# A Mamba and mixture-of-experts layer: decays and C in PSUM, one buffer for w, state and product, three banks for the experts

## The diff under test

Decays go into PSUM, a ring of four banks in chunk 0 and of two in chunk 1. ScalarE writes chunk 0's and chunk 1's first two there directly; the other 14 of chunk 1 it first computes into SBUF (`aside`) and copies into the ring later (`bring`). C of chunk 1 is spread by TensorE into PSUM as chunk 0's is, and its eight loads by DMA are gone. w, state and product of a state share one of eight slots of SBUF, each written over the one before. Chunk 1's first 12 products are added one by one by GpSimd to a `chain` that starts from D times xc; TensorE sums the chain and the last four products, and VectorE adds none. The experts' gates and ups go round three banks. The taps come as one row, spread by TensorE; the feed-forward block's relu and other evacuations of PSUM move from VectorE to ScalarE; GpSimd and the DMA queue get tables of places, and all tables are new. The core of the diff:

```diff
-    DA_RING, W_RING, H_RING, HC_RING, STAGE_RING, B_RING, C_RING = 14, 6, 3, 4, 3, 4, 4
+    SLOTS, STAGE_RING, B_RING = 8, 3, 4
+    DIRECT, CHAIN = 2, 12
...
+        def slot(g):
+            return slots[:, g % SLOTS, :]
+        def gate_bank(g):
+            return ps_e[2 * g % 3]
+        def up_bank(g):
+            return ps_e[(2 * g + 1) % 3]
+        def decay(g):
+            return ps_d[g % 4] if g < NS else ps_d[g % 2]
...
+            def aside(n):
+                exps(NS + n, dA[:, n - DIRECT, :, :], dA_stored)
+            def bring(n):
+                act.wait_ge(dA_stored, n - DIRECT + 1)
+                act.wait_ge(zeroed, 4)
+                act.wait_ge(scanned, steps(NS + n - 2))
+                fn(decay(NS + n)[:, :], dA[:, n - DIRECT, :, :].rearrange("p t l -> p (t l)"), ACT.Copy).then_inc(dA_ready, 1)
...
-                nc.vector.tensor_tensor_scan(h[:, g % H_RING, :], dA[:, g % DA_RING, :, :].rearrange("p t l -> p (t l)"),
-                                             w[:, g % W_RING, :], 0.0, ALU.mult, ALU.add).then_inc(scanned, 1)
+                nc.vector.tensor_tensor_scan(slot(g)[:, at], decay(g)[:, at], slot(g)[:, at], 0.0,
+                                             ALU.mult, ALU.add).then_inc(scanned, 1)
...
-                tt(both(slot(c, n)), both(h[:, g % H_RING, :]), twice(c_pair[:, tile(n % 2)]), ALU.mult).then_inc(read_out, 1)
+                    tt(both(slot(g)), both(slot(g)), twice(bank[:, tile(n % 2)]), ALU.mult).then_inc(read_out, 1)
...
-            def add_quad(r):
...
+            def add(n):
+                if n == 0:
+                    pool.wait_ge(dx_ready, 1)
+                else:
+                    pool.wait_ge(chained, n)
+                pool.wait_ge(read_out, steps(NS + n))
+                tt(chain[:, :], chain[:, :], slot(NS + n), ALU.add).then_inc(chained, 1)
...
+            def sum_last(n):
+                pe.wait_ge(read_out, steps(NS + n))
+                mm(ps_y[:, :], ident[:, :], slot(NS + n), start=False, stop=n == NS - 1).then_inc(y_summed, 1)
```

More of the change, by code:

```diff
@@ L31 @@
 PACKED = _at
[L37 to L41, removed]
[7 rows of a table removed]
[L49 to L59, removed]
+PE_AT = {"c 2": -39.4, "c 3": -39, "z 1": -36.4, "c 4": -34.7, "x_proj 1": -34.6, "dt_proj 1": -34, "c 5": -31.7,
[4 rows of a table added]
+         "turn_y": 19.8}
+DVE_AT = {"split_bc 1": -36.7, "dt_x 1": -33.3, "scan 0": -8.6, "scan 1": -7.03, "read 0": -7, "read 1": -6.4,
[6 rows of a table added]
+ACT_AT = {"split_hi 1": -34.5, "scale_x": -29.5, "aside 2": -26.5, "aside 3": -25.5, "aside 4": -24.5,
[6 rows of a table added]
+          "split_down 1": 10, "split_down 2": 11, "split_down 3": 12, "turned_h": 13, "relu 0": 13.6, "relu 1": 13.7,
+          "relu 2": 14.8, "relu 3": 14.9, "high_x": 15.5, "split_down 4": 15.7, "split_down 5": 16,
+          "split_down 6": 17, "take_sum": 17.1, "split_down 7": 18}
+POOL_AT = {"w 1": -54, "w 2": -48.3, "w 3": -47.5, "w 4": -47.2, "w 5": -47.1, "split_lo 0": -47.0003, "w 6": -47,
[10 rows of a table added]
+SP_AT = {"store_bc 0": 2.3, "b 2": 3.6, "down 0": 3.64, "b 3": 4.4, "down 1": 4.44, "b 4": 5, "b 5": 5.4,
[4 rows of a table added]
 def placed(table, start, end):
@@ L300, in _ @@
                 load_expert(e)
[L301 to L319, removed]
+            for name, numbers in placed(SP_AT, 0, 99):
+                if name == "expert":
+                    load_expert(*numbers)
+                if name == "down":
+                    load_down(*numbers)
+                if name == "store_bc":
+                    store_bc(*numbers)
+                if name == "b":
+                    load_b(*divmod(numbers[0], NQ))
+                if name == "tail_weights":
+                    sp.dma_start(wout_sb[:, :, :], wout.rearrange("(t p) n -> p t n", p=P)).then_inc(tailw_loaded, DMA)
+                    sp.dma_start(w1_sb[:, :], w1).then_inc(tailw_loaded, DMA)
+                    sp.dma_start(w2_sb[:, :, :], w2.rearrange("(k p) n -> p k n", p=P)).then_inc(tailw_loaded, DMA)
             for c in range(NCH):
@@ L341, in turn1, with conv @@
+            def turn1(c, dst):
                 pe.wait_ge(ln_done[0], c + 1)
                 pe.wait_ge(ident_made, 1)
-                turn(0, c, ps_g[c], xn[:, c, :, :].rearrange("p j d -> p (j d)"))
-            def conv(c, t):
-                if t == 0:
-                    pe.wait_ge(xnT_ready, c + 1)
-                since(pe, xc_ready, NT * (c - 1) + t + 1)
+                if c == 1:
+                    pe.wait_ge(xnT_ready, 1)
+                turn(0, dst, flat(xn[:, c, :, :]))
+            def conv(c, t, dst):
+                pe.wait_ge(xnT_ready, c + 1)
+                if c == 1 and t == 0:
+                    pe.wait_ge(w_first, 1)
+                    pe.wait_ge(b_copied[0], 1)
@@ L387, in spread, with sum_y @@
                 last.then_inc(s, 1)
-            def spread_b():
-                pe.wait_ge(bc_ready, 1)
-                spread(ps_b, 0, 0, b_spread)
             def spread_c(q):
-                pe.wait_ge(bc_ready, 1)
+                c = q // NQ
                 if q == 1:
-                    pe.wait_ge(w_first, 1)
-                since(pe, read_out, 2 * (q - 1))
-                spread(ps_cs[q % 2], 0, NS + 2 * q, c_spread)
-            def sum_y(q):
-                if q == 0:
+                    pe.wait_ge(bc_rows, 1)
+                before = 1 if q == NQ + 1 else 2
+                if q == NQ + 2:
+                    pe.wait_ge(ln_done[2], 1)
+                elif q >= before:
+                    pe.wait_ge(read_out, steps(2 * (q - before) + 1))
+                if c:
+                    pe.wait_ge(bc_ready, 2)
+                spread(c_bank(q), c, NS + 2 * (q % NQ), c_spread)
+            def sum_y(n):
+                if n == 0:
                     pe.wait_ge(dt_ready, NT)
@@ new lines, in sum_chain, with add_in @@
+            def sum_chain():
+                pe.wait_ge(chained, CHAIN)
+                pe.wait_ge(read_out, steps(NS + 13))
+                mm(ps_y[:, :], ident[:, :], chain[:, :], start=True, stop=False)
+            def sum_last(n):
+                pe.wait_ge(read_out, steps(NS + n))
+                mm(ps_y[:, :], ident[:, :], slot(NS + n), start=False, stop=n == NS - 1).then_inc(y_summed, 1)
+            def add_in(a, dst, first):
+                for j in range(NJ):
+                    mm(dst[:, blk(j)], ident[:, :], a[:, j, :], start=(first and j == 0), stop=False)
@@ L433, in out_proj @@
+            def out_proj(c, dst, done=True):
+                for t in range(NT):
+                    pe.wait_ge(y2_ready, NT * c + t + 1)
+                    for j in range(NJ):
                         last = mm(dst[:, blk(j)], y2[:, t * L + j * P:t * L + (j + 1) * P], wout_sb[:, t, :],
-                                  start=(c == 1 and j == 0 and t == 0), stop=(j == NJ - 1 and t == NT - 1))
-                last.then_inc(out_done, 1)
+                                  start=(c == 1 and j == 0 and t == 0), stop=(done and j == NJ - 1 and t == NT - 1))
+                if done:
+                    last.then_inc(out_done, 1)
@@ L453, in ffn2, with project, gates @@
                     last.then_inc(ffn2_done, 1)
-            def up(c, p):
-                g, (e, half) = c * PAIRS + p, divmod(p, 2)
-                pe.wait_ge(w_lo_made, e + 1)
-                pe.wait_ge(w_hi_made, e + 1)
+            def project(g, part, dst, s):
+                c, p = divmod(g, PAIRS)
+                e, half = divmod(p, 2)
+                for i in range(2):
+                    f = blk(2 * half + i)
+                    mm(dst[:, tile(i)], w_lo[:, e, part, f], x_hi[:, c, :], start=True, stop=False)
+                    mm(dst[:, tile(i)], w_hi[:, e, part, f], x_hi[:, c, :], start=False, stop=False)
+                    if p == 0 and part == 0 and i == 0:
+                        pe.wait_ge(x_lo_ready, c + 1)
+                    last = mm(dst[:, tile(i)], w_hi[:, e, part, f], x_lo[:, c, :], start=False, stop=True)
+                last.then_inc(s, 1)
+            def gates(g):
+                c, p = divmod(g, PAIRS)
+                pe.wait_ge(w_lo_made, p // 2 + 1)
+                pe.wait_ge(w_hi_made, p // 2 + 1)
                 if p == 0:
@@ L461, in up, with ups @@
                 since(pe, hm_ready, g - 1)
-                for part, dst, s in ((0, ps_g[p % 2], gates_full), (1, ps_u[p % 2], ups_full)):
-                    for i in range(2):
-                        f = blk(2 * half + i)
-                        mm(dst[:, tile(i)], w_lo[:, e, part, f], x_hi[:, c, :], start=True, stop=False)
-                        mm(dst[:, tile(i)], w_hi[:, e, part, f], x_hi[:, c, :], start=False, stop=False)
-                        if p == 0 and part == 0 and i == 0:
-                            pe.wait_ge(x_lo_ready, c + 1)
-                        last = mm(dst[:, tile(i)], w_hi[:, e, part, f], x_lo[:, c, :], start=False, stop=True)
```

(342 more changed lines are left out.)

377 lines of the change are left out of this document (135 added, 242 removed), and 37 rows, old and new, of tables (ACT_AT, DVE_AT, PE_AT, POOL_AT).

## The program it belongs to

```python
def _mamba(x, ...):                       # d_inner 256, 16 states
    xi, z = split(x @ in_proj_w.T)
    xc = silu(causal_conv4(xi) + conv_b)
    dt, B, C = split(xc @ x_proj_w.T)
    dt = softplus(dt @ dt_proj_w.T + dt_proj_b)
    dA = exp(dt[..., None] * A)           # the decay
    dBx = dt[..., None] * B * xc[..., None]   # w
    h = dA_t * h + dBx_t                  # a scan over the 256 steps
    y = sum_n(h * C_t) + D * xc
    return (y * silu(z)) @ out_proj_w.T

x = x + _mamba(layernorm(x) * g + b)
x = x + relu(layernorm2(x) @ w1.T + b1) @ w2.T + b2
x = layernorm(x0 + x)                     # x0: the input
for wg, wu, wd in experts:                # 8 experts of 512
    acc = acc + (silu(x @ wg) * (x @ wu)) @ wd
out = layernorm(x + acc)
```

## Where the time went without the edit

| | |
|---|---|
| median of three runs | 212.46 us (212.32 to 212.69) |
| span of the profiled execution, its slowest core | 209.7 us |
| TensorE matmul busy | 155.9 us (74%) |
| VectorE busy | 159.8 us (76%) |
| ScalarE busy | 83.8 us (40%) |
| GpSimd busy | 109.9 us (52%) |
| 32 scans on VectorE | 58.3 us, 1849 ns each |
| 31 products w on GpSimd | 55.1 us, 1806 ns each |

### One profiled run, no edit

One profiled execution on the slowest core, in us unless ns is written; L12 is line 12 of the kernel. 1 busy time (PEld: TensorE's weight loads), 2 busy tenths in 40 slices (PEclk: granted clock), 3 DMA queues, 4 the chain that ended last, 5 costly groups with the idle time before them and its releaser, 6 DMA issues.

```text
span 209.7 us, 2563 instructions; the slowest of 8 cores (203.0 to 209.7 us)
## 1 busy us (share of the span) xinstructions
PE 155.9 (74%) x846; PEld 127.2 (61%) x846; DVE 159.8 (76%) x211; ACT 83.8 (40%) x157; POOL 109.9 (52%) x77
## 2 busy tenths in 40 slices
PE   7470995657519993956784956579798999999990
PEld 5350872223213782853662944549597999999990
DVE  2489599999997679999999999965527666554533
ACT  5110999609997004221310211604143644445520
POOL 1257679999760199966986683943808010000001
PEclk9997698888996999799558896968888888888887
DMA  5960299896392011318950000000000000000000
GB/s 67 283 209 0 38 205 277 263 237 174 80 224 98 0 21 32 100 15 177 159 104 0 0 0 0 0 0 0 3 0 0 0 5 25 0 3 2 0 3 25
DMA packets 12946, 14.82 MB, mean 71 GB/s; under 512 B 1373, under 2 KB 7557, under 8 KB 12933
## 3 DMA queue, kind: packets, MB, share of 16 engines
q1 hardware_dynamic: 12501, 14.04, 28.1%
q10 hardware_dynamic: 432, 0.61, 1.3%
HBM read 14.33 MB, written 0.33 MB: 70 GB/s over the span
## 4 chain that ended last, share of the span: by engine, by line
issue 36%; DVE 32%; PE 12%; POOL 9%; DMA 6%; ACT 3%; DVEq 1%; POOLq 0%; ACTq 0%
DVE h L812 9%; DVE hc L836 8%; DMA b_rep<-bc_dram 5%; DVE xn L758 3%; POOL w L1046 3%; DVE hc L855 3%; POOL w_lo L1071 3%; POOL rstd L1033 2%; PE ps_m L497 2%; DVE hm L928 2%; DVE hc L851 1%; DVE w_hi L909 1%; DVE diag_d L961 1%; ACT dA L631 1%; PE ps_c L450 1%
## 5 line engine op out<-in xcount | busy, mean ns | idle before, releaser
L812 DVE TENSOR_TENSOR_SCAN h<-dA,w 128x512 f32<-128x512 f32 x32 | 58.3, 1849 | 0.1
L1046 POOL TENSOR_TENSOR w<-u,b_rep 128x512 f32<-128x512 f32 x31 | 55.1, 1806 | 4.7 <-DMA b_rep<-bc_dram 2.0
L673 ACT ACTIVATE sg<-ps_g 128x512 f32<-128x512 f32 x32 | 19.2, 599 | 58.9 <-PE ps_g L469 51.0
L1033 POOL TENSOR_TENSOR rstd<-ve,minus_half 128x2 f32<-128x2 f32 x8 | 6.4, 804 | 67.9 <-DVE ve L753 67.8
L928 DVE TENSOR_TENSOR hm<-sg,ps_u 128x512 f32<-128x512 f32 x32 | 21.8, 681 | 22.8 <-PE ps_u L469 15.6
L631 ACT ACTIVATE dA<-dt,a_neg 128x255 f32<-128x255 f32 x64 | 26.1, 494 | 14.3 <-DVE h L812 14.3
L412 PE MATMUL ps_y<-hc,ident 128*128 128x512 f32 x32 | 20.2, 772 | 14.6 <-DVE hc L836 14.6
L465 PE MATMUL ps_g<-x_hi,w_lo 128*128 128x256 f32 x64 | 24.2, 377 | 6.8 <-DVE hm L928 6.8
L1071 POOL TENSOR_TENSOR w_lo<-w_stage,w_hi 128x1024 fp32r<-128x1024 f32 x8 | 21.9, 2753 | 5.3 <-DVE w_hi L909 3.7
L465 PEld LDWEIGHTS ps_g<-x_hi,w_lo 128*128 128x128 f32 x64 | 14.7, 230 | 10.1 <-issue 9.8
L412 PEld LDWEIGHTS ps_y<-hc,ident 128*128 128x128 f32 x32 | 6.7, 228 | 22.9 <-DVE hc L836 20.0
(11 more groups left out here) (154 smaller groups left out, 330.8 us busy)
## 6 DMA issues: line engine op xcount, KB each, us to landing
b_rep<-bc_dram SPq DMA_DIRECT2D x15, 256.0 KB, 6.7
w_stage<-wg SPq DMA_DIRECT2D x8, 256.0 KB, 7.7
w_stage<-wu SPq DMA_DIRECT2D x8, 256.0 KB, 8.5
w_down<-wd SPq DMA_DIRECT2D x8, 256.0 KB, 6.7
c_rep<-bc_dram SPq DMA_DIRECT2D x8, 256.0 KB, 6.4
hc<-conv_rows ACTq DMA_DIRECT2D x1, 512.0 KB, 7.6
w_sb<-w SPq DMA_DIRECT2D x2, 256.0 KB, 9.0
xf<-x SPq DMA_DIRECT2D x2, 128.0 KB, 5.6
```

What stands on the lines that cost most here:

```text
L673: fn(sg[:, p % 2, :], ps_g[p % 2][:, :], ACT.Silu).then_inc(silu_ready, 1)
L812: nc.vector.tensor_tensor_scan(h[:, g % H_RING, :], dA[:, g % DA_RING, :, :].rearrange("p t l -> p (t l)"), w[:, g % W_RING, :], 0.0, ALU. ...
L1046: tt(both(w[:, g % W_RING, :]), both(u[:, c, :]), twice(b_rep[:, q % B_RING, tile(n % 2)]), ALU.mult).then_inc(w_ready, 1)
```

## Expected

VectorE was taken to bound the kernel until about 138 us. Savings of 19, 7, 9.5 and some 4 us made 40 on VectorE, of which 28 were taken, giving 184 us, between 173 and 197.

## Timing with the edit

The edit saved 21.7% of the run time.

The changed kernel took 165.55 and 166.81 us against 212.57 us (median of 4) for the kernel before: a ratio of 0.783, 95% interval 0.779 to 0.787, so 46 us less. The profiled execution took 166.81 us; its slowest core spans 165.0 us, where that of before spans 209.7.

What follows compares the result with a forecast made beforehand.

Steps and rivals of the forecast that it cites:

- VectorE sets the pace until 138 us: Up to chunk 1's experts: VectorE busy 20.86 of 21 us from 26 to 47 and 13.86 of 14 from 124 to 138.
- GpSimd becomes the next limit: After the change: GpSimd gets 12 adds instead of 7; 43 products and adds of about 1.4 us are 60 us beside splits.
- VectorE and GpSimd get in each other's way only where VectorE reads two SBUF operands: In scans, chunk 1's products and adds: with PSUM operands, scans fall from 1.85 to about 1.25 us, products from 1.11 to 0.68.
- The sum of 40 us saved on VectorE: On VectorE: scans save 19 us, chunk 1's products 7, five lost adds 9.5, taps, relu and moved splits some 4.
- the five adds of 9.5 us: Adds that VectorE loses: four of 1.7 us and one of 2.7 us, saving 9.5 us.
- the small operations: Taps, relu and splits moved away from VectorE, saving some 4 us.
- Of these 40 us 28 reach the end: Whole kernel: VectorE's 40 us saving is not all on the path, so 28 us is taken.
- Chunk 0's tail: Before chunk 0's experts: a chain of small steps, claimed to stay; no size given.
- the last 34 us of TensorE: Chunk 1's experts, filling TensorE from 170 to 204 us, claimed to stay.
- The strongest way to a slower kernel: Scans no faster from PSUM; five GpSimd adds of 1.7 us and decay copies hold VectorE up: 218 us; chance of slower 0.05.

## Afterwards

### Why the prediction was wrong

Point by point, with what each step said.

- **VectorE sets the pace until 138 us, and what shortens its work moves the end.** This held for the kernel before. In the changed kernel's 34 us beside chunk 0's experts GpSimd is busy for 33.2 and VectorE for 28.8; that GpSimd becomes the next limit was forecast.
- **VectorE and GpSimd get in each other's way only where VectorE reads two SBUF operands, and decays and C in PSUM end that.** Right for the scans and products, and the main cause of the outcome. With the decays alone put back into SBUF, the changed kernel took 191.1 us instead of 166, with scans of 2.13 instead of 1.22 us; with chunk 1's decays alone put into PSUM, the kernel before took 202.9 us instead of 212.5. So the decays in PSUM account for 25 of the 46 us. With chunk 1's C alone back in SBUF the changed kernel took 170.0 us: another 4. The two runs undo one part each, so that their sum, 29 us, is only roughly what both bring. The word "only" went too far: in the kernel before, a cast of 128x1024 with one SBUF input took 2.60 us beside a split on GpSimd (which makes the low part of an expert's weights) and 0.69 without, and a pair of chunk 1's normalisations, one SBUF tensor each, took 2.45 us where 1.02 and 0.61 are enough now. The Trainium skill, "SBUF — State Buffer", section "Who interferes with whom", says that a VectorE instruction with two SBUF inputs contends with a GpSimd instruction that reads SBUF. By the same section of the Trainium skill, one with at most one SBUF input does not, outside the modes that use two ports. The scans agree, with 2.13 us from SBUF against 1.22 with the decay in PSUM.
- **The sum of 40 us saved on VectorE.** Its large terms were good: 58.3 us of scans became 38.2 (20 saved, 19 forecast), the five adds of 9.5 us are gone, and all products together fell from 27.5 to 21.0 us (6.5 saved, 7 forecast). VectorE's total fell by 47.9 us, from 159.8 to 111.9: the small operations gave 12 instead of the 4 of the forecast, with the shorter casts and normalisations among them.
- **Of these 40 us 28 reach the end, since chunk 0's tail and the last 34 us of TensorE stay.** This step failed. The stretches with the scans, from the first scan to the last product with C, became 25.3 us shorter, while VectorE's busy time in them fell by 32. So 28 was near for them, but by luck as much as by reasoning, as the discount of 12 was not worked out from any stretch. Chunk 0's tail did nearly stay, 16.6 us instead of 18.3 from its last product to x_hi, the input of its experts. But the stretches that I held fixed, or did not count, became 19.4 us shorter: 3.8 before the first scan, 11.6 in chunk 1's tail between its last product with C and its x_hi, 4.0 from there to the end. I never counted chunk 1's tail as a stretch of its own, although it was 31 us long.

What made that tail long can be seen in the chain of waits of the kernel before (start us, us, what):

```profile
131.11 1.11 DVE hc L836
...
132.31 2.71 DVE hc L851
...
135.04 2.72 DVE hc L855
...
137.81 2.07 PE ps_y L419 x2
...
146.49 2.45 DVE xn L758 x2
```

and of the kernel after:

```profile
97.21 1.28 POOL chain L1083
...
98.54 1.12 PE ps_y L434 x2
...
101.48 1.72 PE ps_y L438 x4
...
111.03 0.35 DVE xn L834
```

Before, VectorE made two adds of 2.7 us after the last product, both operands in SBUF and GpSimd at its splits, and only then could TensorE sum; a normalisation took 2.45 us. After, GpSimd has finished the chain before the last product, TensorE sums it and the last four products, and no add stands between. Neither the shorter tail nor the earlier first scan is the work of the decays' bank. With the decays put back into SBUF the changed kernel has the same tail of 19.6 us and an equally early first scan (21.0 us on its slowest core); with chunk 1's decays alone put into PSUM the kernel before keeps a tail of 32.1 us and its first scan at 25.7. So the rest of the change shortened both. How much each part of it gave is read from the chains of waits and is an estimate: in the tail 5.5 us for the two adds that are gone and 3.3 for the two pairs of normalisations (2.45 and 2.46 us before, 1.02 and 0.61 after). The rest, some 3 us, may be TensorE's clock in the tail (0.80 before, 1.00 after); another core of the kernel before had 0.93 there and needed 29.5 us instead of 31.1. Before the first scan, a cast of 2.60 us and two diagonals of 1.33 us each on VectorE stand in the old chain; in the changed kernel that cast takes 0.68 us and ScalarE makes the diagonals. No run took one of these away alone, so their shares stay open.

The last stretch is a matter of TensorE's clock. From chunk 1's x_hi to the last hm the two slowest cores of the kernel before took 39.4 and 39.5 us at a granted clock of 0.81, and four other cores of the same execution 34.3 to 34.4 us at full speed (2.4 GHz). The changed kernel's cores took 34.3 to 34.4 us at full speed too, and 35.9 us on the slowest, with 0.95 over this stretch. So the work there did stay, as forecast, and its clock did not; what raised it, no run shows. The same 16 us of the kernel before, on its slowest core and on one that spans 203.0 us:

```profile
180.00:196.00 16.00, 16.00 (x122) 16.00 (x121) 8.92 (x14) 7.03 (x14) 0.00 (x0) 0.81 0.01 2
```

```profile
180.00:196.00 16.00, 16.00 (x140) 16.00 (x140) 9.69 (x15) 8.42 (x16) 0.00 (x0) 1.00 0.01 3
```

TensorE is busy throughout on both, with 122 and 140 matmuls. A forecast that takes TensorE's last stretch as fixed takes its clock as fixed too.

The last point stands apart from the failed step:

- **The strongest way to a slower kernel: the scan is no faster from PSUM, and five more adds on GpSimd and ScalarE's copies hold VectorE up.** It did not come. VectorE waited 0.4 us for ScalarE's copies, and 43 products and adds on GpSimd took 54.3 us (38.9 and 15.4), at 1.28 us each in the mean instead of the 1.4 that I had allowed.

### What to carry to other kernels

When one instruction shows a best case and a median far apart, and GpSimd works beside it, compare its neighbours by where their operands lie: those with one operand in PSUM show what the others pay. Here, moving one operand of each pair to PSUM sped up both engines, and paid even with a copy by ScalarE: with chunk 1's decays alone copied into PSUM, the kernel before became 9.6 us faster. And cut the whole span into stretches before discounting a saving: here 28 us were forecast and 25 came from the stretches with the scans, but 19 us more came from stretches that had been called fixed or were not counted. Read the granted clock of each stretch with its length: the 0.81 of the last one stood in the profile of the kernel before.

### What the runs showed of the hardware

The loss is mutual and close to equal: where the scans read both decay and w from SBUF, a scan went from 1.22 to 2.13 us in the median and w from 1.28 to 2.18, so 0.9 us each. The longest scan there started at 49.32 us, just behind a split of 128x1024 that GpSimd ran from 49.26 for 2.35 us; it took 3.36 us, 2.14 more than undisturbed, and ended 1.07 us after the split. The Trainium skill, "SBUF — State Buffer", section "Who interferes with whom", calls the shared pair of ports a lock held for a whole instruction. The 2.14 us beside a split of 2.35 agree with that.

Operations of VectorE with a single SBUF tensor were stretched too. The four normalisations of chunk 1 (`tensor_scalar`) took 1.22 to 1.32 us each in the kernel before, with GpSimd at its splits, and 0.33 to 0.75 in the changed kernel; a cast of 128x1024 took 2.60 us beside a split of 2.34 and 0.69 without. The Trainium skill, in the same section of "SBUF — State Buffer", names `tensor_scalar` among the operations that can take the shared pair. Here it shows in the two traces, without a run of its own.

TensorE's granted clock differed within a die: during chunk 1's experts in the kernel before, cores 4 and 5 ran at 0.81 and cores 6 and 7 at 1.00.
